# First normalization of a transformer layer: V units five tiles behind the transposes, w_qk loaded ahead of w_v

## The edit

"v" units run five tiles behind the transposes in place of two. The "qk" units stay where they were in the loop. The loops of TensorE and ScalarE get three more turns at the end; the units' numbers follow. GpSimd issues the load of the first pair's `w_qk` ahead of `w_v`.

```diff
+V_LAG = 5
 def unit_order():
     units = []
-    for t in range(NT + 2):
-        if t >= 2:
-            units.append(("v", t - 2, 0))
-        if t >= 4 and t % 4 < 2:
+    for t in range(NT + V_LAG):
+        if t >= V_LAG:
+            units.append(("v", t - V_LAG, 0))
+        if 4 <= t < NT + 2 and t % 4 < 2:
             units.append(("qk", 0, t % 4, t // 4 - 1))
...
             te.wait_ge(l_idn, 32)
-            for t in range(NT + 2):
+            for t in range(NT + V_LAG):
...
                 if t >= NT:
-                    te.wait_ge(act_xlT, t - 1)
-                if t == 2:
+                    te.wait_ge(act_xlT, min(t - 1, NT))
+                if t == V_LAG:
                     te.wait_ge(l_cst, 32)
                     te.wait_ge(dve_const, 1)
-                if t >= 2:
-                    unit_mm(("v", t - 2, 0), 0, KC + 1)
-                if t >= 4 and t % 4 < 2:
+                if t >= V_LAG:
+                    unit_mm(("v", t - V_LAG, 0), 0, KC + 1)
+                if 4 <= t < NT + 2 and t % 4 < 2:
...
-            for t in range(-4, NT + 3):
-                if 2 <= t - 1 < NT + 2:
-                    unit_evict(("v", t - 3, 0))
+            for t in range(-4, NT + V_LAG + 1):
+                if V_LAG <= t - 1:
+                    unit_evict(("v", t - 1 - V_LAG, 0))
                 if t == 5:
                     c.wait_ge(l_bqk, 16)
-                if 5 <= t and (t - 1) % 4 < 2:
+                if 5 <= t < NT + 3 and (t - 1) % 4 < 2:
                     unit_evict(("qk", 0, (t - 1) % 4, (t - 1) // 4 - 1))
...
+            load_wqk(0)
             load_wv(0)
-            load_wqk(0)
```

## The program it belongs to

```python
x = x + attn(layernorm(x), Wq, bq, Wk, bk, Wv, bv, Wo, bo)   # causal, RoPE on q and k
x = x + ffn(layernorm(x), w_gate, w_up, w_down)
# ffn: fp4_linear(silu(fp4_linear(x, w_gate)) * fp4_linear(x, w_up), w_down)
# fp4_linear(x, w): quantize x and w in blocks of 16 to {0, .5, 1, 1.5, 2, 3, 4, 6} * max/6, then x @ w.T
```

## Baseline

| | before |
|---|---|
| time, median of 3 | 1158.82 us (1158.7 to 1161.92) |
| the profiled execution: its own time | 1156.92 us |
| its span (first to last instruction, slowest core) | 1155.4 us |
| TensorE matmul busy | 1043.4 us, 90% |
| VectorE busy | 978.6 us, 85% |
| ScalarE busy | 694.4 us, 60% |
| TensorE on the chain that ended last | 69% |

### Profiler output for the unedited kernel

The page is one execution under the profiler, slowest core; times in us unless marked ns, Lnnn a source line. Parts: engine busy times, 40 slices in busy tenths (PEclk is TensorE's granted clock), DMA queues, the critical chain, the costliest instruction groups (busy, mean ns, idle before and its releaser), DMA issues.

```text
span 1155.4 us, 17351 instructions; the slowest of 8 cores (1147.2 to 1155.4 us)
## 1 busy us (share of the span) xinstructions
PE 1043.4 (90%) x5640; PEld 417.2 (36%) x5640; DVE 978.6 (85%) x966; ACT 694.4 (60%) x920; POOL 145.4 (13%) x138
## 2 busy tenths in 40 slices
PE   1899999999999898987697579899999999999996
PEld 0343333333333232322132134444444444444442
DVE  4598987778898999998677668999999999999974
ACT  3678878787878888888344455444444444444430
POOL 1101111111121111111101001111111111111110
PEclk9999999999999999978598879999999999999998
DMA  9977776766867695658699960133323333333312
GB/s 211 257 157 162 175 157 149 150 143 156 183 165 178 141 179 127 148 133 198 142 292 211 230 208 13 37 75 77 87 72 73 74 72 70 72 81 74 67 45 61
DMA packets 185624, 153.14 MB, mean 133 GB/s; under 512 B 152896, under 2 KB 156992, under 8 KB 184896
## 3 DMA queue, kind: packets, MB, share of 16 engines
q1 hardware_dynamic: 178464, 132.11, 48.5%
q0 software_dynamic: 3904, 8.39, 4.5%
q10 hardware_dynamic: 3168, 11.54, 3.5%
HBM read 94.98 MB, written 25.82 MB: 105 GB/s over the span
## 4 chain that ended last, share of the span: by engine, by line
PE 69%; DVE 8%; issue 7%; DMA 7%; ACT 5%; SPq 3%; POOL 1%; ACTq 0%; DVEq 0%; POOLq 0%
PE ps L828 13%; PE ps L839 12%; PE ps L857 12%; PE ps L718 9%; PE ps L738 6%; PE ps L771 6%; PE ps L707 4%; PE ps L755 3%; ACT PT L940 2%; PE ps L745 2%; DMA qx<-wd 2%; DMA x_a<-x 1%; DMA rb<-rscr 1%; DVE qx L1146 1%; DVE qx L1138 1%
## 5 line engine op out<-in xcount | busy, mean ns | idle before, releaser
L940 ACT ACTIVATE PT<-ps 128x1024 bf16<-128x1024 f32 (+1 forms) x320 | 280.1, 910 | 46.1 <-PE ps L745 29.4
L828 PE MATMUL ps<-wgT,xqT 128*128 128x512 bf16 (+1 forms) x768 | 170.9, 366 | 9.0 <-DMA xqT<-xqb 8.3
L839 PE MATMUL ps<-wuT,xqT 128*128 128x512 bf16 (+1 forms) x768 | 167.9, 361 | 0.0
L857 PE MATMUL ps<-wdT,hqT 128*128 128x512 bf16 x704 | 160.2, 384 | 6.5 <-DMA hqT<-hqb 6.5
L738 PE MATMUL ps<-qk 64*128 64x512 bf16 (+3 forms) x640 | 118.3, 364 | 34.1 <-ACT PT L940 32.2
L1519 POOL TENSOR_SCALAR qs_bmc<-qs_bm 128x64 f32<-128x64 f32 (+1 forms) x68 | 78.4, 1152 | 538.1 <-DVE qs_bm L1125 531.7
L718 PE MATMUL ps<-xlT,wqk 128*128 128x512 bf16 x512 | 144.7, 383 | 1.4 <-ACT vat L925 1.4
L1016 ACT ACTIVATE h_u<-ps,rstd 128x512 f32<-128x512 f32 (+1 forms) x96 | 62.3, 649 | 105.7 <-PE ps L828 105.7
L771 PE MATMUL ps<-PT,vat 128*64 128x512 bf16 (+3 forms) x640 | 124.0, 385 | 1.0 <-ACT vat L950 0.8
L1020 ACT ACTIVATE h_y<-ps,rstd 128x512 f32<-128x512 f32 (+1 forms) x96 | 62.5, 651 | 79.3 <-PE ps L839 79.3
L828 PEld LDWEIGHTS ps<-wgT,xqT 128*128 128x128 bf16 x768 | 75.6, 99 | 91.4 <-issue 13.5
(11 more groups left out here) (89 smaller groups left out, 1289.5 us busy)
## 6 DMA issues: line engine op xcount, KB each, us to landing
qx<-wu SPq DMA_DIRECT2D x22, 512.0 KB, 4.3
qx<-wg SPq DMA_DIRECT2D x22, 512.0 KB, 4.3
x_a<-x SPq DMA_DIRECT2D x16, 512.0 KB, 15.1
qx<-wd SPq DMA_DIRECT2D x16, 512.0 KB, 4.6
out<-x_t SPq DMA_DIRECT2D x16, 512.0 KB, 2.8
sw<-qk SPq DMA_DIRECT2D x56, 128.0 KB, 2.4
rb<-rscr SPq DMA_DIRECT2D x28, 256.0 KB, 4.4
xscr<-x_t ACTq DMA_DIRECT2D x12, 512.0 KB, 6.9
```

The costliest lines, as they stand in the source:

```text
L828: mm = te.matmul(g_bank[k][:, 0:cn], xqT[t % 2].ap()[:, kc, :], wgT.ap()[:, n0:n1, kc, :], start=(kc == 0), stop=(kc == KC - 1))
L839: mm = te.matmul(u_bank[k][:, 0:cn], xqT[t % 2].ap()[:, kc, :], wuT.ap()[:, n0:n1, kc, :], start=(kc == 0), stop=(kc == KC - 1))
L857: mm = te.matmul(psO[t % 2][:, nh * 512:(nh + 1) * 512], hqT[q % NH].ap()[:, jj, :], wdT.ap()[:, 4 * nh:4 * nh + 4, j, :], start=(j == 0), ...
L940: c.activation(PT[n % NPT].ap()[:, :, o:512], PS[n % 2].ap().rearrange("p (h f) -> p h f", h=2)[:, :, o:512], AFT.Exp, bias=-12.0, scale=0.125
```

## Expected

TensorE was taken to bound the first normalization, its end moving from 90.0 us to the later of 35 + 53 = 88 and 72 + 16.9 = 89; about 1 us gained, perhaps one more from VectorE: 1157.0 us, range 1153.5 to 1161.0.

## On the chip

The kernel now needs 0.77% more time.

The kernel became slower: 1169.58 us (median of 5 runs, 1167.78 to 1173.51) against 1161.02 us (median of 5, 1158.7 to 1161.92); the ratio is 1.0077 with a 95% interval of 1.0047 to 1.0106, which is 5.5 to 12.3 us. It was forecast at 1157.0 us. Some executions of a kernel on all eight cores fall into a slower state of the chip; medians and ratios here leave them out, and a ratio is estimated by itself, so that it need not be the quotient of two medians.

What follows compares the result with a forecast made beforehand.

Steps and rivals of the forecast that it cites:

- The tail: First normalization, after the last transpose: six V units and two q/k units follow, some 16.9 us, against 10.4 before.
- the start of the tail: First normalization: last tile normalized at about 71 us, ScalarE not held behind V; tail starts near 72.
- The other sum: TensorE in the first normalization: w_v lands at 35 us, the work left takes 53 us, so it ends at 88.
- small gaps: TensorE after w_v lands: some 3 us of gaps that a deeper backlog can cover.
- The way to the other side: Last tile normalized no earlier, last transpose at 75.6, tail ends at 92.5, kernel 1161.5 us; slower given chance 0.12.

Runs made afterwards that it cites:

- the last run: Changed kernel, but V0 to V2 run in turn 5, V3 and V4 in turn 6, banks emptied earlier; 1161.02 us against 1162.42, ratio 1.0003.

## Looking back

### Why the prediction was wrong

**The main cause.** The kernel is slower because three V units (one V unit is V of one tile of x, 2.14 us of TensorE) moved from a stretch where TensorE had nothing else to do to the end of the stage, where nothing covers them. By 45 us TensorE had run four V units and two q/k units before, and one and two with V five tiles behind (each on the core that ended last). The last transpose did not move (78.8 and 78.9 us, mean of the cores), and six V units instead of three follow it, so attention's first scores start at 95.3 instead of 88.8 us. With the lag alone, in the old load order, they start at 96.0 and the kernel takes 1.0049 times as long (1.0020 to 1.0079); with a lag of three tiles, in the old order, at 91.3. With the whole change kept, but the first five V units run in turns 5 and 6 of TensorE's loop over the tiles and ScalarE's emptying of their banks moved ahead of its waits for data, they start at 89.7 and the ratio is 1.0003 (0.9979 to 1.0027).

**What held.** The change adds no work: busy time is equal to within 0.5 us on TensorE, VectorE and ScalarE. The tail, the units behind the last transpose, was sized rightly: with six V units and two q/k units it lasts 16.8 us on the slowest core (78.34 to 95.14), where 16.9 was forecast. A later end of the stage does reach the end of the kernel: 6.5 us at the first scores stand against 8.9 us in the time by its ratio, inside the interval of 5.5 to 12.3 us.

**The step that failed** is the start of the tail. The prediction had the last tile normalized at about 71 us, since ScalarE would no longer be held behind V, and the tail start at 72. The last tile was normalized no earlier than before (73.3 against 73.1 us, mean of the cores), and the last transpose stayed where it was. On the slowest core the tile was normalized at 73.09 and its transpose came only at 78.34, behind the units and the transpose that stand ahead of it in TensorE's list. ScalarE was freed of one wait and ran into the next: tile 6 waits for statistics that stand behind a tile of x (VectorE idle until 35.46), the next square root for some that stand behind a weight block (until 40.44). The emptying of the unit banks follows in the same list. With two banks, TensorE can be no more than two units ahead of it, and so each turn of its loop waits for the same data as ScalarE's turn, whatever number V bears in it. The time taken for the last statistics was also too early: 67.9 us is where their sums were done, but the factor that the normalization needs (`negm`) stands behind two rounding steps in VectorE's list and was written at 70.92 before, at 69.70 after. From 60 to 72 us the chain of waits on the slowest core runs through VectorE's list and then ScalarE's, in both kernels; TensorE, which the prediction took for the bound of the stage, isn't it there.

**The other sum failed for the same reason.** It took the work left at w_v's arrival (35 us) to run on, 53 us long, to 88, with 3 us of small gaps covered by the deeper backlog. V did start at 35.2 on the slowest core, but that is luck: its row shows no wait for w_v, it was simply next in TensorE's list. TensorE was then busy for only 5.6 us from 35 to 45 (2.85 + 2.71), and of the small gaps behind 50 us not one closed (3.3 us before and after). A backlog of V units doesn't fill a gap if the loop gives each turn one unit and the turn itself waits. Making the backlog up with two V units each in turns 6, 7 and 10 gave back only 2.1 us of the stage: from 45 us on TensorE is busy for 30.7 of 34 us, and on seven cores the clock fell as well (on the one core without a fall 3.4 us came back).

**The way to the other side** that the prediction named was half right: the last tile normalized no earlier than before, and six V units behind its transpose. But it let the transpose follow the tile at once, at 75.6, and so had the tail end at 92.5 and the kernel take 1161.5 us. The transpose's place in TensorE's list, behind the units of all turns before, was left out; it kept the transpose at its old 78.9 us (mean) and the stage's end at 95.3.

**The load order** is not what made the change slow. Alone, with V two tiles behind, it costs 3.1 us of stage and a ratio of 1.0030 (1.0011 to 1.0049); the first V unit then waits for w_v until 33.68 instead of 29.46. With V five tiles behind the first unit is one of q, and the new order brings its weights in time: without it that unit waits for w_qk on every core (4.83 us, until 34.22, on one). The two parts together end the stage at 95.3, the lag alone at 96.0.

**The clock** isn't the cause either, though it differs: with the change, TensorE's granted clock fell below 1.00 on seven of the eight cores somewhere between 38 and 54 us, before the change on none. The core without a fall reaches its first scores at 95.1 us, the other seven at 94.7 to 96.9; and with the lag alone no core's clock fell in the stage, and they come at 95.3 to 96.6.

**What stays open.** In the profiled executions the delay grows from 7.6 us at the last attention matmul to 9.8 us at the first of the output projection (569.6 - 562.0 and 576.9 - 567.1). The growth goes with the lateness of the stage: with the lag alone the delay goes from 6.8 to 10.9 us, and with the V units run in the wait for data, where the stage ends 0.9 us late, from 0.5 to 1.3. What makes it grow is not shown. On the core that ended last, VectorE's waits for the broadcast denominators (`rb`) at one line, between 500 and 600 us, rose from 8.6 to 14.6 us (before and after on the same core); but on another they fell from 10.2 to 9.7. Nor is it shown which of the two moves of the last run, the units' or the emptying's, gave how much of the stage back.

### What to carry to other kernels

Work that fills a wait has a place as well as an amount: before putting it off, count which units run while the stage stands for data, and what covers them at the new place. A longer distance between producer and consumer can be lost in the list of the engine that frees the buffers; here the late start of V cost 6.5 us of the stage with that list in its old order, and 0.9 us with the banks emptied ahead of the waits and the V units run in the gap. Bounds that assume an engine runs on without gaps should be checked against the first wait of every turn.

### What the runs showed of the hardware

The order of two loads in one queue changed what a third got. With w_qk ahead of w_v the first transpose, which needs only x from another queue, starts at 19.4 to 19.9 us (means of four kernels), with w_v ahead at 17.2 to 17.4 (three kernels). The Trainium skill, "DMA: Bandwidth & Descriptors", section "Queues, rings and completion order", says that a DMA engine serves its queues in turn, a whole packet at a time. That would fit if w_qk, read in longer rows than w_v (8 KB against 2 KB by the kernel's source), goes in larger packets; no run here shows that or changes the row length alone.

Behind gaps in TensorE's work the clock fell on most cores, not on all. After, on core 2, TensorE had stood for 2.67 and 2.77 us, with 2.3 us of work between; the V unit behind the second gap took 3.24 us against 1.89. In the stretches around it (the third column from the right is the granted clock) the clock falls to 0.50, which is 1.2 GHz, and returns:

```profile
44.00:46.00 2.00, 0.87 (x3) 0.38 (x4) 1.85 (x4) 1.69 (x4) 0.00 (x0) 0.88 0.98 363
46.00:48.00 2.00, 2.00 (x6) 0.61 (x4) 1.90 (x6) 0.73 (x2) 0.00 (x0) 0.50 1.00 345
48.00:50.00 2.00, 2.00 (x14) 0.90 (x14) 1.95 (x3) 2.00 (x3) 1.02 (x2) 0.77 0.79 250
```

On core 4 the gaps were 1.37 and 3.07 us and the unit behind them took 1.89; it is the only one of the eight whose clock stayed at 1.00. The first unit of the stage took 3.0 to 3.6 us on the cores of every kernel, while the granted clock in its stretch reads 1.00; the rows don't tell why.
